# First expert layer: weight transposes and rotary angles inside it, up products one group ahead, one GpSimd pass on VectorE

**Profiler page.** The page is one execution under the profiler, slowest core; times in us unless marked ns, Lnnn a source line. Parts: engine busy times, 40 slices in busy tenths (PEclk is TensorE's granted clock), DMA queues, the critical chain, the costliest instruction groups (busy, mean ns, idle before and its releaser), DMA issues. The chain is left out here.

```text
span 2150.8 us, 29905 instructions
## 1 busy us (share of the span) xinstructions
PE 1664.0 (77%) x8242; PEld 1103.1 (51%) x8262; DVE 1250.7 (58%) x2797; ACT 898.3 (42%) x2804; POOL 701.1 (33%) x672
## 2 busy tenths in 40 slices
PE   5666668636545547886999999999999777999975
PEld 3454533224223225664566666666666555677753
DVE  3888759975956454554566666666666241222255
ACT  3555520133223207774455545554555311333311
POOL 0223246310433450113344434443444047000075
PEclk9899879755666679998999999999999879999997
DMA  3111520000011210020000000000010242333332
GB/s 100 37 37 37 225 114 0 0 16 25 30 49 59 69 59 13 12 110 10 8 8 5 5 7 7 5 5 7 7 47 0 91 122 105 96 103 103 94 101 87
DMA packets 68343, 108.51 MB, mean 50 GB/s; under 512 B 9819, under 2 KB 55515, under 8 KB 67547
## 3 DMA queue, kind: packets, MB, share of 16 engines
q1 hardware_dynamic: 58563, 83.26, 11.5%
q0 software_dynamic: 8704, 23.08, 3.4%
q10 hardware_dynamic: 1008, 1.31, 0.2%
HBM read 60.04 MB, written 41.29 MB: 47 GB/s over the span
## 5 line engine op out<-in xcount | busy, mean ns | idle before, releaser
L1630 ACT ACTIVATE x_prob<-x_s,x_nb,x_rs 128x256 f32<-128x256 f32 x256 | 142.5, 562 | 183.3 <-DVE x_nb L1739 183.0
L503 ACT ACTIVATE a_prob<-a_ps_s,a_nmax 128x128 f32<-128x128 f32 x512 | 180.3, 389 | 0.6 <-DVE a_nmax L593 0.5
L2239 POOL DMA_INDIRECT m_got<-moe_out,m_slot_u x64 | 61.5, 961 | 237.2 <-DMA moe_out<-m_ysb 210.9
L1797 POOL TENSOR_TENSOR x_qr<-x_own,x_other 128x512 f32<-128x512 f32 x64 | 81.0, 1266 | 160.2 <-DVE x_other L1682 135.1
L1540 PE MATMUL x_s<-x_kT,x_qT 128*128 128x256 f32 x512 | 132.4, 382 | 0.0
L1489 PE MATMUL x_F<-w_x_wq,x_xT 128*128 128x512 f32 x256 | 121.9, 599 | 6.9 <-ACT x_kT L1621 6.9
L1558 PE MATMUL x_o<-x_pT,x_v 128*128 128x512 f32 x256 | 122.3, 600 | 6.1 <-ACT x_pT L1638 6.1
L1964 PE MATMUL m_bank<-mxq,m_xT 128*128 128x352 f32 x256 | 100.8, 526 | 28.2 <-DVE m_hs L2157 27.7
L503 ACT ACTIVATION_READ_ACCUMULATOR a_prob<-a_ps_s,a_nmax 128x1 f32 x512 | 117.6, 230 | 0.0
L1566 PE MATMUL x_p<-w_x_wo,x_oT 128*128 128x256 f32 x512 | 113.2, 379 | 0.0
L2171 DVE TENSOR_TENSOR m_h<-m_bank,m_sl 128x176 f32<-128x176 f32 x79 | 27.0, 341 | 142.9 <-ACT m_sl L2117 142.9
(11 more groups left out here) (322 smaller groups left out, 4129.8 us busy)
## 6 DMA issues: line engine op xcount, KB each, us to landing
moe_in<-zero SPq DMA_DIRECT2D x20, 512.0 KB, 15.1
m_xs<-moe_in SPq DMA_DIRECT2D x79, 128.0 KB, 2.1
moe_out<-m_ysb SPq DMA_DIRECT2D x79, 128.0 KB, 1.7
a_wv<-in_L_ffn_mxw SPq DMA_DIRECT2D x12, 512.0 KB, 3.6
w_ex_gu<-in_L_ffn_expert_gu SPq DMA_DIRECT2D x1, 5632.0 KB
mx_out<-mx_ysb SPq DMA_DIRECT2D x10, 512.0 KB, 3.0
a_xs<-X SPq DMA_DIRECT2D x32, 128.0 KB, 3.0
w_ex_down<-in_L_ffn_expert_down SPq DMA_DIRECT2D x1, 2816.0 KB
```

What stands on the lines that cost most here:

```text
L503: m = nc.scalar.activation(prob[:, h, :], ps_s[:, bank, at, :], ACT.Exp, bias=nmax[:, bank, at:at + 1], accum_out=sums[u][:, h:h + 1])
L1630: m = nc.scalar.activation(prob[i % 2][:, e, :], ps_s[i % 2][:, e, :], ACT.Exp, bias=nb[:, h:h + 1], scale=rs[u][:, h:h + 1], accum_out=su ...
```

**Starting point.**

| what | before |
|---|---|
| time, median of 3 (range) | 2153.15 us (2153.04 to 2155.19) |
| profiled execution, its own time | 2152.63 us |
| span of that execution's trace | 2150.8 us |
| mean granted clock of TensorE | 0.885 |
| busy in the span: TensorE, VectorE, ScalarE, GpSimd | 77%, 58%, 42%, 33% |
| first weight transpose to first logits | 455.65 to 488.31 us |
| first quantisation | 518.68 us |
| first transposes of the groups to last output copy | 602.71 to 734.16 us |

**Reference program.**

```python
def _L0_ffn_ref(x, gate_w, w13, w2, sw1, sw2, sw3, expert_bias):
    scores = sigmoid(xf @ gate_w.T)
    _, sel = top_k(scores + expert_bias, 2)
    top_scores = take_along_axis(scores, sel, axis=1)
    top_scores = top_scores / (sum(top_scores) + 1e-20)
    order = argsort(sel.reshape(-1))
    routed = xf[order // 2] * top_scores.reshape(-1)[order][:, None]
    xq = mxfp8_qdq(routed)
    h13 = ragged_dot(xq, swapaxes(mxfp8_qdq(w13), 1, 2), counts)
    h = silu(h13[:, :hidden]) * h13[:, hidden:]
    hq = mxfp8_qdq(h)
    routed_out = ragged_dot(hq, swapaxes(mxfp8_qdq(w2), 1, 2), counts)
    shared = silu(xf @ sw1.T) * (xf @ sw3.T) @ sw2.T
    return shared + routed_sum

# second layer, cross attention: cosines and sines of the positions
freqs = pos * inv_freq
x * cos(emb) + rotate_half(x) * sin(emb)
```

**Patch.**

`prepare_stage` is gone. The weight transposes stand in `sparse_mx_stage` behind the logits and ahead of the shared expert; the angles are made by VectorE ahead of the routing, once instead of twice, and ScalarE makes both tables in the middle of the quantisation, the cosine as sin(pi/2 - |angle|). In the groups TensorE does the up products of group k before the hidden transposes and down products of group k - 2 (before: up of k, then transposes of k + 1, then down of k - 1), ScalarE's order follows that, and stores come one period later. VectorE makes the addition of the rounding constant, GpSimd only the subtraction.

```diff
@@ -845,84 +845,6 @@
-def prepare_stage(nc, g, q, w13q, w2q, pos_dram, cos_t, sin_t, ahead):
...
-def sparse_mx_stage(nc, g, w, w13q, w2q, zeroed, xbuf, ybuf, ahead):
+def sparse_mx_stage(nc, g, w, q, w13q, w2q, pos_dram, cos_t, sin_t, zeroed, xbuf, ybuf, ahead):
...
+        HF, N = RHD // 2, NB * 2
+        pos, posf, freq, quarter = sb("pos", [P, N], I32), sb("posf", [P, N]), sb("freq", [P, HF]), sb("quarter", [P, 1])
+        cosv, sinv = (a.rearrange("p b t f -> p (b t) f") for a in (cos_t, sin_t))
...
@@ -1038,6 +965,9 @@
         with nc.Block() as block:
             @block.sync
             def _(sp):
+                w.fetch(sp)
+                sp.dma_start(pos[:], pos_dram).then_inc(angles_in, 16)
+                sp.dma_start(freq[:], g["freq_dram"]).then_inc(angles_in, 16)
                 for loads in ahead:
                     loads.fetch(sp)
                 sp.wait_ge(scattered, 16 * K * NB)
...
-                    if has(-2):
-                        sp.wait_ge(y_in, 2 * (k - 1))
-                        sp.dma_start(ybuf[bass.ds((k - 2) * T * P, T * P), :].rearrange("(t p) d -> p t d", p=P),
-                                     ysb[u][:]).then_inc(y_stored[u], 16)
-
-                groups(period, sp, 0, 2)
+                    if has(-3):
+                        sp.wait_ge(y_in, 2 * (k - 2))
+                        sp.dma_start(ybuf[bass.ds((k - 3) * T * P, T * P), :].rearrange("(t p) d -> p t d", p=P),
+                                     ysb[1 - u][:]).then_inc(y_stored[1 - u], 16)
+
+                groups(period, sp, 0, 3)
 
             @block.tensor
             def _(pe):
-                pe.wait_ge(w.sem, w.total)
-
                 def rows_transposed(i):
                     pe.wait_ge(qT_in, count(i - 1))
                     for r in range(QROWS):
...
+                    pe.wait_ge(wt_in, count(i - 1))
+                    for t in range(WROWS):
+                        for kc in range(KC):
+                            at = kc * WROWS + t if i < E else (t // 2) * 4 + kc * 2 + t % 2
+                            m = nc.tensor.transpose(bank16[i % 2][:, at, :], q[:, i, t * D + kc * P:t * D + (kc + 1) * P], ident_b[:])
+                    m.then_inc(wt_done, 1)
 
                 def shared_up(r):
                     pe.wait_ge(sh_ready, count(r - 1))
...
                 def all_groups():
-                    e = {0: expert_numbers(nc, "mx", expert, 0, T, E - 1)}
-                    tokens_transposed(0)
-                    for k in range(G + 1):
+                    e = {}
+                    for k in range(G + 2):
                         if k < G:
+                            tokens_transposed(k)
+                            e[k] = expert_numbers(nc, "mx", expert, T * k, T, E - 1)
                             group_up(k, e[k])
-                        if k + 1 < G:
-                            tokens_transposed(k + 1)
-                            e[k + 1] = expert_numbers(nc, "mx", expert, T * (k + 1), T, E - 1)
-                        if k:
-                            hidden_transposed(k - 1)
-                            group_down(k - 1, e.pop(k - 1))
+                        if k >= 2:
+                            hidden_transposed(k - 2)
+                            group_down(k - 2, e.pop(k - 2))
                 rows_transposed(0)
                 rows_transposed(1)
+                pe.wait_ge(w.sem, w.total)
                 for i in range(NPAIR):
                     logits(i)
                     if i + 2 < NPAIR:
                         rows_transposed(i + 2)
+                for i in range(WG):
+                    weights_transposed(i)
                 shared_rows(0, FIRST)
+                pe.wait_ge(wt_in, WG)
                 pe.wait_ge(map_ready, 1)
                 pe.wait_ge(sh_ready, FIRST)
                 pe.wait_ge(acc_ready, FIRST)
...
                 nc.scalar.activation(th[:], ps_l, ACT.Tanh, scale=0.5).then_inc(tanh_ready, 1)
+                for i in range(WG):
+                    act.wait_ge(wt_done, i + 1)
+                    dst = w13q[:, i].rearrange("p c o -> p (c o)") if i < E else w2q[:, 2 * (i - E):2 * (i - E) + 2].rearrange("p e c o -> p (e c o)")
+                    nc.scalar.copy(dst, bank16[i % 2].rearrange("p a s -> p (a s)")).then_inc(wt_in, 1)
+                def tables():
+                    act.wait_ge(angles_ready, 1)
+                    nc.scalar.activation(cosv, cosv, ACT.Sin, bias=quarter[:, 0:1], scale=-1.0)
+                    nc.scalar.activation(sinv, sinv, ACT.Sin)
                 def shared_silu(r):
                     act.wait_ge(up_done, r + 1)
...
                 def period(j, u, has):
                     k = 2 * j + u
-                    if has(0):
-                        for t in range(T):
-                            act.wait_ge(h_done, T * k + t + 1)
-                            if has(-1):
-                                act.wait_ge(h_ready, T * (k - 1) + t + 1)
-                            nc.scalar.activation(sl[t][:], ps_h[t][:, 0:F], ACT.Silu).then_inc(silu_ready, 1)
                     if has(1):
                         act.wait_ge(xe_done, k + 2)
                         if has(-1):
                             act.wait_ge(h_done, T * k)
                         nc.scalar.copy(xeT[1 - u].rearrange("p t c s -> p (t c) s"), ps_x[:]).then_inc(xe_in, 1)
+                        for t in range(T):
+                            act.wait_ge(h_done, T * (k + 1) + t + 1)
+                            if has(0):
+                                act.wait_ge(h_ready, T * k + t + 1)
+                            nc.scalar.activation(sl[t][:], ps_h[t][:, 0:F], ACT.Silu).then_inc(silu_ready, 1)
                     if has(-1):
                         act.wait_ge(qh_done, k)
                         if has(-3):
@@ -1229,6 +1179,8 @@
                         shared_silu(i)
                     if i:
                         shared_in(i - 1)
+                    if i == NPAIR // 2:
+                        tables()
                 groups(period, act, 1, 1)
                 for r in range(FIRST, NB + 1):
                     if r < NB:
...
             def _(dve):
+                def angles():
+                    ct = Chain(dve, trig_steps, 8)
+                    ct.start(0)
+                    nc.vector.memset(quarter[:], float(np.pi / 2))
+                    dve.wait_ge(angles_in, 32)
+                    ct.link(nc.vector.tensor_copy(posf[:], pos[:]))
+                    ct.link(nc.vector.tensor_tensor(sinv, bcast(posf[:, :], HF), freq[:, :].unsqueeze(1).to_broadcast([P, N, HF]), ALU.mult))
+                    ct.link(nc.vector.tensor_scalar(cosv, sinv, 1 / (2 * np.pi), None, ALU.mult))
+                    ct.link(nc.vector.tensor_scalar(cosv, cosv, NEAREST, NEAREST, ALU.add, ALU.subtract))
+                    for part in TWO_PI:
+                        ct.link(nc.vector.scalar_tensor_tensor(sinv, cosv, -part, sinv, ALU.mult, ALU.add))
+                    ct.link(nc.vector.tensor_scalar(sinv, sinv, 3.1415925, -3.1415925, ALU.min, ALU.max))
+                    nc.vector.scalar_tensor_tensor(cosv, sinv, -1.0, sinv, ALU.mult, ALU.max).then_inc(angles_ready, 1)
+                    ct.end()
                 ch = Chain(dve, steps, 11 + order.links())
                 ch.start(0)
                 ch.link(order.clear(nc))
+                angles()
                 dve.wait_ge(w.sem, w.total)
                 dve.wait_ge(tanh_ready, 1)
                 ch.link(nc.vector.tensor_scalar(sc[:], th[:], 0.5, 0.5, ALU.mult, ALU.add))
...
 
-                ch_ = Chain(dve, dh, 4)
+                ch_ = Chain(dve, dh, 5)
                 cc = Chain(dve, dc, 1)
 
...
+                        ch_.link(mx_magic(nc, ch_.link, blocks(hv[u]), hleast[u][:, :], blocks(hm[u])))
+                        nc.vector.tensor_tensor(hv[u][:], hv[u][:], hm[u][:], ALU.add).then_inc(hm_ready, 1)
                         ch_.end()
 
                 cb = Chain(dve, dback, 2 * NB)
...
                     k = 2 * j + u
                     if has(0):
                         pool.wait_ge(hm_ready, k + 1)
-                        nc.gpsimd.tensor_tensor(hv[u][:], hv[u][:], hm[u][:], ALU.add).then_inc(pool_added, 1)
-                        pool.wait_ge(pool_added, k + 1)
                         nc.gpsimd.tensor_tensor(hv[u][:], hv[u][:], hm[u][:], ALU.subtract).then_inc(hr_ready, 1)
 
                 groups(period, pool, 0, 0)
...
-        prepare_stage(nc, g, mxq, w13q, w2q, t["pos"], cos_t, sin_t, ahead=[w_mx])
-        sparse_mx_stage(nc, g, w_mx, w13q, w2q, zero_mx, scratch["mx_in"], scratch["mx_out"], ahead=[w_a1])
+        sparse_mx_stage(nc, g, w_mx, mxq, w13q, w2q, t["pos"], cos_t, sin_t, zero_mx, scratch["mx_in"], scratch["mx_out"], ahead=[w_a1])
         first.close()
 
         with ExitStack() as outer:
```

(12 more changed lines are left out.)

**Outcome.** The edit saved 2.4% of the run time.

The changed kernel takes 2100.91 us (median of 4 runs, 2099.72 to 2101.53), the kernel before 2153.1 us on the same chip (median of 4, 2151.84 to 2155.19): ratio 0.9756, 95% interval 0.9739 to 0.9773, 52 us faster. The profiled execution took 2100.8 us; its span is 2099.0 us against 2150.8. The mean granted clock of TensorE is 0.897 against 0.885.

The account below looks back on a forecast made before the run. The prediction had VectorE (some 9.2 us) and TensorE (9 to 10 us) set a group period of 9.5 us. Its sum was 2153 - 16 (front) - 22 (groups) - 1 (tail) = 2114 us, between 2104 and 2126.

Parts of the forecast that it names:

- the front: Stretch up to the first quantisation: it was to start near 502.5 us instead of 518.68, saving 16 us.
- the ten groups: Loop over the expert groups: with up products ahead, 9.5 us a period instead of 12.5, saving about 22 us.
- the tail: After the last group: about 1 us shorter, GpSimd's 2.3 us less VectorE's 1.22.
- the period of the groups: One turn of the expert groups: 9.5 us, VectorE needing some 9.2 and TensorE some 9 to 10.
- TensorE's chain: TensorE in one group: 6.5 us plus two copies of about 1.2 us, some 9 to 10 at clock 0.64.
- VectorE's sum: VectorE in one group: 7.6 us plus the 1.22 us addition it takes over plus gaps, some 9.2.
- the 31 of the removed stage: Saving before the first quantisation that the forecast rejected for 16 us, as weight transposes stand between logits and shared expert.
- GpSimd's pass: Rounding-constant addition moved from GpSimd to VectorE in each group: 1.22 us more for VectorE, about 1 us saved after the last.
- The slower end: In the groups: TensorE's ordered queue makes one serial loop of over 14 us, ending near 2158 us; slower had 0.02.

**Why the prediction was right in its parts and too small in its sum.**

The prediction was 2114 us, between 2104 and 2126: 16 us saved in the front, 22 us in the ten groups, 1 us in the tail behind them. Measured were 2100.91 us, with 19.7, 30.0 and 1.0 us in the same three places. The direction, the places and the order of their sizes were right; two terms were too small.

**The main cause.** The outcome comes above all from the up products that run one group ahead. Before, VectorE's product of a group waited for a silu of ScalarE, that for an up product, and that stood in TensorE's queue behind the down products of two groups earlier, which waited for VectorE's clip of that group: a loop through three engines of 12.5 us, in which VectorE was busy 61% of the time. One turn of it in the kernel before, from the clip (L951) over hidden transposes, down and up products and silu to the product (L1301):

```profile
644.42 1.22 DVE L951 SCALAR_TENSOR_TENSOR mx_hq<-mx_hmost,mx_hv 128x1024 bf16<-128x1024 f32 x1
...
645.70 1.03 PE L1130 MATMUL mx_half<-ident_b,mx_hq 128*128 128x128 bf16 x8 [3.57 <-DVE mx_hq L951]
...
647.93 1.89 PE L1139 MATMUL mx_bank<-w2q,mx_hqT 128*128 x8 [1.19 <-ACT mx_hqT L1218]
...
650.03 2.04 PE L1120 MATMUL mx_bank<-w13q,mx_xeT 128*128 x7 [0.22 <-issue]
...
650.79 0.38 ACT L1208 ACTIVATE mx_sl<-mx_bank 128x256 f32<-128x256 f32 x1 [0.36 <-PE mx_bank L1120]
...
651.21 1.82 DVE L1301 TENSOR_TENSOR mx_hv<-mx_bank,mx_sl 128x256 f32<-128x256 f32 x4 [3.70 <-ACT mx_sl L1208]
```

With only this order put back (ScalarE's order and the stores with it), the kernel took 2131.93 us on a chip where before took 2155.36: 28 of the 52 us gone, and first to last product 108.3 us, as before (108.9), against 78.9. These 28 us hold the order's own 20 and some 9 of the pass moved off GpSimd, which pays only in the new order. The merged front alone, with the old order and both passes on GpSimd, took 2131.28 us there, 23 us below before. That the two engines wait for each other through the up products, and that up products ahead end it, the forecast had right.

**The step that failed: the period of the groups.** The forecast set it at 9.5 us, from a VectorE that needs some 9.2 us and a TensorE that needs 9 to 10 us at a granted clock of 0.64, so that both bind. It is 8.77 us, and VectorE alone sets it. Two sizes were wrong.
- TensorE's chain was priced at the clock of the old loop. With the waits gone, the granted clock in the groups rose from 0.64 to 0.83, and TensorE's busy time for seven groups fell from 45.28 to 31.96 us, so its chain did not bind. With two of VectorE's passes left out of each group the period fell further, to 6.46 us at a granted clock of 0.95; together with the 97% of the time that VectorE is busy in the changed kernel, this shows that VectorE alone sets its period.
- VectorE's sum was 0.4 us too large. The four products took 0.42 us each, 1.7 in a group, while their operands arrived one after another; with the silus long done they take 1.41 together. Some of VectorE's passes also overlap their ends, 1.14 us from start to start for the addition of 1.22 us, where the forecast had put gaps.

The multiplication in this term is wrong too: ten groups that each save 12.5 - 9.5 us are 30 us and not the 22 that the forecast writes, without a reason. Done as written it would have met the measured 30.0 by luck. The traces show what 9.5 us would have saved: of the nine periods between first and last product only eight are full ones, and the first, which has no clip, became 1.3 us longer (5.1 to 6.3 us from one reduction to the next). Eight times 3.0 less 1.3 is near 23, so 22 has the size that goes with 9.5 us. Of the 8 us that it lacks, eight periods of 8.77 instead of 9.5 us make 6; most of the rest is that the eight took 12.67 us each before, where the window of seven gave 12.46.

**The front.** The forecast saw that the weight transposes would stand between the logits and the rank (each row's place among the rows of its expert, which VectorE's slot arithmetic needs), so that the front would save 16 us, not the 31 of the removed stage. That mechanism is right: with the transposes moved behind the first up products, the first quantisation came 7.5 us earlier than in the changed kernel. This term was too small as well: it measured 19.7 us, because of two things. The up products did not wait for the last weight copies, they started at 490.27 us beside them. And they were priced at the 5.83 us that they took behind thin logits; behind the weight transposes the granted clock stood at 1.00, and they took 3.65 us. Put right behind the logits again, they took 5.86 us at 0.63. The logits' start at 461, the end of the copies at 492 and the angles hidden beside the logits came as forecast (460.4, 491.6 and 476.3 us).

**GpSimd's pass.** The forecast counted 1.22 us a period for VectorE and 1 us gained in the tail, and named no other worth. The tail is right (1.0 us). But the pass is worth more in the new order: with both passes back on GpSimd the kernel took 2113.14 us where before took 2155.36, a ratio of 0.9797 against 0.9756, 9 us. In the old order it was worth nothing between first and last product (108.6 us with two passes, 108.3 with one), as the loop hid it. In the new order the clip waits for GpSimd's second pass, 2.35 us there against 1.22 us for the addition on VectorE: a steady period takes 9.6 us against 8.77. Of this, 0.3 to 0.4 us come from a small mask of VectorE that is held while the pass runs. So a full VectorE gained by taking work on, because its next step waited for the slower engine. The Trainium skill, page Perfetto Trace Analysis, section Optimizing Scalar/DVE Operations, says that moving work from a saturated VectorE to GpSimd may make sense but might not help, since the two share a port; here the measurement is on the cautious side: with the addition on GpSimd the kernel took 9 us longer.

**The slower end** that was named, a TensorE loop of over 14 us a group and a time near 2158 us, was far off: with two of VectorE's passes left out that loop fits into 6.5 us at a granted clock of 0.95. Its sum was off as well: 17 us lost in the groups and 16 gained in front give 2154.

**What to carry to other kernels.**

Where an engine is 61% busy and its waits lead through a loop of other engines, look for the product that stands in the queue behind work of the round before, and put it ahead; then price the new round by the engine that becomes full, by start-to-start distances, not by durations with gaps. Do not carry TensorE's durations of a thin stretch into a denser one: read the granted clock beside them, and give the estimate at both levels. A pass that is worth nothing in a loop that waits can be worth much once the waits are gone, so measure the parts of a change in the order in which they unlock each other. Multiply each term out again before it goes into the sum.

**What the runs showed of the hardware.**

- A small VectorE operation can be held for the whole length of a GpSimd pass. The mask of 128x32 int32 elements takes 0.18 us, but 2.27 to 2.29 us when GpSimd's second 128x1024 pass had begun 0.1 us earlier; in the kernel before that happened in one group of ten (2.27 us at 615.78, behind a pass that began at 615.67). VectorE's reduction beside GpSimd took 1.22 us, as without it, and four products from PSUM took 1.41. The Trainium skill, page SBUF — State Buffer, section Who interferes with whom, states this as an exclusive lock: whoever issues first holds the shared port pair for the whole instruction, and a tensor_scalar can ask for it while a tensor_reduce does not. The trace agrees on both.
- TensorE's granted clock was higher where the same work of a group stood in a shorter period: 0.64 at 12.46 us, 0.83 at 8.77, 0.95 at 6.46. It was 0.63 for up products behind the thin logits and 1.00 for the same products behind the weight transposes, 5.86 against 3.65 us. 1.00 is the level of 2.4 GHz; the others lie between that and the level of 1.2 GHz (0.50), as means over a stretch. In the changed kernel it stood at 0.50 through the logits (460.3 to 478.3 us), still at 0.50 in the first weight transposes and at 1.00 in the last (487.0 to 490.2). In the front the higher clock took 2.2 us off the path. In the groups VectorE sets the period, and what the clock is worth there no run shows.
